# Leaving out the unread identity products on TensorE in a four-layer vision tower

**Profiler page.** One profiled execution on the slowest core, in us unless ns is written; L12 is line 12 of the kernel. 1 busy time (PEld: TensorE's weight loads), 2 busy tenths in 40 slices (PEclk: granted clock), 3 DMA queues, 4 the chain that ended last, 5 costly groups with the idle time before them and its releaser, 6 DMA issues.

```text
span 578.1 us, 11203 instructions
## 1 busy us (share of the span) xinstructions
PE 530.5 (92%) x3358; PEld 449.8 (78%) x3358; DVE 369.7 (64%) x944; ACT 280.8 (49%) x602; POOL 26.7 (5%) x33
## 2 busy tenths in 40 slices
PE   3569999999999999999999899889799998878997
PEld 2348977999999999999987679678579986556886
DVE  2668937676767676767763256577456655735686
ACT  3253422665555556666654656522355565162232
POOL 0100100000000000000000000205200001000000
PEclk9868969999999999999999999969999999988899
DMA  7100000565555555655540025200014310001463
GB/s 284 61 2 1 3 0 21 173 152 178 153 178 156 174 158 173 167 163 169 161 130 18 1 91 168 75 0 1 0 39 141 109 29 14 2 0 39 124 189 93
DMA packets 28223, 54.74 MB, mean 95 GB/s; under 512 B 3568, under 2 KB 5952, under 8 KB 28064
## 3 DMA queue, kind: packets, MB, share of 16 engines
q1 hardware_dynamic: 28192, 54.34, 31.4%
HBM read 53.86 MB, written 0.47 MB: 94 GB/s over the span
## 4 chain that ended last, share of the span: by engine, by line
PE 79%; DVE 11%; ACT 5%; DMA 3%; issue 2%; SPq 0%; POOL 0%; DVEq 0%; ACTq 0%
PE ps L314 77%; DMA cst<-in_consts 2%; ACT lnv L739 2%; DMA w_sb<-in_w 1%; DVE xn L1016 1%; ACT rstd L739 1%; DVE t L1046 1%; PE ps L394 1%; ACT qm L739 1%; ACT t L739 0%; DVE r_rank L1217 0%; DVE r_s L1216 0%; DVE r_oh L1230 0%; DVE ea L1446 0%; ACT ab L739 0%
## 5 line engine op out<-in xcount | busy, mean ns | idle before, releaser
L314 PE MATMUL ps<-xr,wr 128*128 128x260 f32 x1276 | 287.4, 340 | 0.9 <-DVE tb L1278 0.7
L314 PE MATMUL ps<-gb,w_sb 128*128 128x260 f32 x768 | 232.0, 385 | 0.5 <-DVE gb L1282 0.2
L314 PEld LDWEIGHTS ps<-xr,wr 128*128 128x128 f32 x1276 | 205.7, 191 | 29.9 <-issue 3.9
L739 ACT ACTIVATE ab<-ps,w_sb 128x260 f32<-128x260 f32 x352 | 167.6, 478 | 112.5 <-PE ps L314 112.0
L1282 DVE TENSOR_TENSOR gb<-ab,cb 128x260 f32<-128x260 f32 x352 | 150.8, 429 | 96.5 <-ACT ab L739 80.6
L314 PEld LDWEIGHTS ps<-gb,w_sb 128*128 128x128 f32 x768 | 118.9, 189 | 4.5 <-DVE gb L1282 4.2
L1170 DVE TENSOR_TENSOR wr<-w_sb,wr 128x256 fp32r<-128x256 f32 (+1 forms) x96 | 42.4, 441 | 0.2
L314 PE MATMUL ps<-cst 128*128 128x252 f32 x134 | 34.1, 386 | 0.7 <-DVE t L1401 0.6
L1163 DVE CAST wr<-w_sb 128x256 fp32r<-128x256 f32 (+1 forms) x96 | 28.7, 299 | 4.3 <-DMA w_sb<-in_w 2.7
L314 PEld LDWEIGHTS ps<-cst 128*128 128x128 f32 x134 | 24.6, 192 | 5.1 <-DVE t L1401 1.0
L739 ACT ACTIVATE ab<-ps 128x260 f32<-128x260 f32 x34 | 13.2, 389 | 28.3 <-PE ps L314 28.2
(11 more groups left out here) (234 smaller groups left out, 502.0 us busy)
## 6 DMA issues: line engine op xcount, KB each, us to landing
cb<-gate_rows SPq DMA_DIRECT2D x88, 260.0 KB, 3.2
w_sb<-in_w SPq DMA_DIRECT2D x72, 257.0 KB, 2.7
w_sb<-in_w SPq DMA_DIRECT2D x8, 514.0 KB, 3.6
w_sb<-in_w SPq DMA_DIRECT2D x16, 192.0 KB, 2.4
mats<-in_mats SPq DMA_DIRECT2D x1, 1280.0 KB, 10.8
cst<-in_consts SPq DMA_DIRECT2D x1, 942.0 KB, 9.4
mats<-in_mats SPq DMA_DIRECT2D x1, 832.0 KB, 6.6
xp<-in_patches SPq DMA_DIRECT2D x1, 512.0 KB, 7.4
```

The lines of the kernel that those rows point to most:

```text
L314: return nc.tensor.matmul(o, lhsT, rhs, start=start, stop=stop, **kw)
L739: return nc.scalar.activation(o, i, f, **kw)
```

**Starting point.**

| what | value |
|---|---|
| time, median of 3 | 574.31 us |
| span of the profiled execution (its own time) | 578.1 us |
| TensorE matmul busy | 530.5 us (92%), 3358 instructions |
| TensorE weight load busy | 449.8 us (78%) |
| VectorE busy | 369.7 us (64%) |
| ScalarE busy | 280.8 us (49%) |
| GpSimd busy | 26.7 us (5%) |
| chain that ended last | TensorE 79%, VectorE 11%, ScalarE 5%, DMA 3%, issue 2% |

**Task.**

```python
h = embed(x)                                   # (8, 64, 128), two noisy linears, gate, projection, positions
h = concatenate([cls_tok, h], axis=1)          # (8, 65, 128)
h = h + attn0(layernorm(h)); h = h + moe0(layernorm(h))    # 64 experts in 8 groups, top 2 and top 2, hidden 256
h = h + attn1(layernorm(h)); h = h + moe1(layernorm(h))    # linear attention; 8 experts, top 1, hidden 256
h = h + attn2(layernorm(h)); h = h + moe2(layernorm(h))    # flow attention; 8 experts, top 2, hidden 512
h = h + attn3(layernorm(h)); h = h + moe3(layernorm(h))    # decayed linear attention; 16 experts, top 3, gated, one shared
```

**Patch.**

`keep_clock` and all its calls are taken out: 2 products in each of the nine normalizations `ln(1)` to `ln(9)`, 1 ahead of layer 0's output projection, the `fill` counts of each routing (20, 3, 5 and 8 products in layers 0 to 3) and 1 more in layer 3's, 5 and 4 in the layer 2 attention, and 2 in the layer 3 attention: 67 products. The output doesn't depend on them.

```diff
--- before.py
+++ after.py
@@ -319,12 +319,6 @@
                     last = mm(ps[:, 2 * k + a, 0:HALF], lhsT, src[:, a * HALF:(a + 1) * HALF], start, stop)
                 return last
 
-            def keep_clock(n):
-
-
-                for _ in range(n):
-                    mm(ps[:, 7, HALF:BANK], const("ident"), cst[:, 0:BANK - HALF])
-
             def halves(k, lhsT, src, ready):
 
                 for a in range(2):
@@ -338,8 +332,6 @@
                 for a in range(2):
                     pe.wait_ge(S["ln_squared"], 2 * k + a + 1)
                     mm(ps[:, 2 + a, 0:HALF], const("mean"), sq[:, a * HALF:(a + 1) * HALF]).then_inc(S["ln_var"], 1)
-                if k > 0:
-                    keep_clock(2)
 
 
             pe.wait_ge(S["ld_patch"], 16)
@@ -432,7 +424,6 @@
                 last.then_inc(ready, 1)
 
             to_features(S["a0_ytok"], S["a0_yT"])
-            keep_clock(1)
             pe.wait_ge(S["a0_yF"], 1)
             halves(1, mat("a0q"), t[3], S["a0_out"])
 
@@ -446,7 +437,6 @@
                 last.then_inc(rt["logits"], 1)
                 if m.gated:
                     shared_hidden(src)
-                keep_clock(m.fill[0])
 
                 pe.wait_ge(S["x_split"], 2 * m.layer + 2)
                 pe.wait_ge(rt["logits_read"], m.layer + 1)
@@ -456,9 +446,7 @@
                         pe.wait_ge(rt["shared_a"], 1)
                     first(m, 0, 0, s)
                 if m.gated:
-                    keep_clock(1)
                     pe.wait_ge(rt["shared_g"], 2)
-                keep_clock(m.fill[1])
                 pe.wait_ge(rt["gates"], m.layer + 1)
                 for k in range(NT):
                     last = nc.tensor.transpose(ps[0:m.E, 4 + k // 4, (k % 4) * TT:(k % 4 + 1) * TT],
@@ -466,10 +454,8 @@
                 last.then_inc(rt["turned"], 1)
                 for s in range(before_gates, m.early):
                     first(m, 0, 0, s)
-                keep_clock(m.fill[2])
                 pe.wait_ge(rt["rows"], m.layer + 1)
                 spread(m, 0)
-                keep_clock(m.fill[3])
                 if m.gated:
                     for a in range(2):
                         mm(ps[:, 6 + a, 0:HALF], ws_sb[:, 2 * D:3 * D], gb[:, 2 + a, :], True, False)
@@ -652,7 +638,6 @@
             pe.wait_ge(S["a2_sig"], 2)
             shifted(2, 2, xr).then_inc(S["a2_ks"], 1)
             pe.wait_ge(S["a2_einp"], 2)
-            keep_clock(5)
             for dlt in range(1, H):
 
                 pe.wait_ge(S["a2_vsplit"], 2)
@@ -665,7 +650,6 @@
                 if dlt + 2 < H:
                     shifted(2 * ((dlt + 1) % 2), dlt + 2, xr).then_inc(S["a2_ks"], 1)
             pe.wait_ge(S["a2_t"], 2 * H)
-            keep_clock(4)
             pe.wait_ge(S["a2_r"], 1)
             halves(2, mat("a2o"), t[5], S["a2_out"])
 
@@ -711,8 +695,6 @@
                     mm(ps[:, 7, 0:HALF], const("blk_one"), t[4][:, b * HALF:(b + 1) * HALF]).then_inc(S["a3_den"], 1)
                 if b == HB - 1:
                     pe.wait_ge(S["a3_den_out"], 2)
-                if b in (HB - 1, HB):
-                    keep_clock(1)
                 pe.wait_ge(S["a3_att"], b + 1)
                 if b == 0:
                     pe.wait_ge(S["a3_vm"], 1)
```

**Effect.** The edit cost 3.7% of the run time.

Without the 67 products the kernel takes 594.92 us, the median of four executions from 594.41 to 595.49; the kernel before took 574.48 us beside it. The ratio is 1.0371, with a 95% interval of 1.0346 to 1.0397: slower by 20.4 us. A few executions of these kernels took over 1.5% longer than the fastest of their kind (one of before here, 587.59 us); they count in the medians and not in the ratios.

A forecast was written before the change was run, and what follows sets the result against it. TensorE was taken to bound the expert loops, VectorE and ScalarE chains the stages between. New clock falls of about +21 us less 3 us of overshoots gave +18 us: 592 us, between 580 and 608 us.

The forecast's parts named there:

- The sign, the place and the size: Whole kernel: slower, through clock falls at routing, normalizations and attention, by +18 us; slower by over 0.5% given 0.90.
- almost idle for over 6 us: Layer 0's routing: without the products TensorE barely works, so its experts' first pass should start at 1.2 GHz, not 2.4.
- hardly any of the 34.1 us of removed products: All 67 products: almost none of their TensorE time lies on the path; layer 0's longest block runs beside VectorE's gate chain.
- The ceiling for one fall: Clock fall at 524 to 528 and the next three stretches: 5.1 us of lost TensorE work, the most one costs.
- 2.5 us as the mean: Each new clock fall: the average cost assumed, less than the most where another engine is the limit.
- Seven to nine new ones: New falls after layers 0-2 routing, layers 1-3 normalizations, twice in layer 2 attention, at layer 3 attention's end: about +21 us.
- the sum of +21 us: All new clock falls together, seven to nine at a mean of 2.5 us, before the 3 us gain is subtracted.
- The 3 us to be gained from overshoots: At some 25 places a product overshoots by at most half its length, 0.1 to 0.3 us: about 3 us gained.

**Why the prediction held as a whole, and which of its terms did not.**

**The main cause.** The kernel became 20.4 us slower (574.48 to 594.92 us) because TensorE's granted clock now falls to 0.50 of full speed (1.2 GHz for 2.4) in the chain of normalization and routing ahead of a layer's experts, where TensorE has waits that the products used to fill, and is still there when the experts begin, a stage that TensorE alone limits. The experts of layers 0 and 1 took 208.24 and 29.10 us at a granted clock of 1.00 before, and 213.47 and 35.29 us at 0.97 and 0.79 after, though they lost three products and one. With the 37 routing products put back and the other 30 left out the kernel took 579.45 us: 15.5 of the 20.4 us are the routings'. With all 67 products in place but only 8 columns wide instead of 252, so with every instruction and weight load kept, it took 594.26 us: the loss isn't in the order or the number of the instructions. With the twenty of layer 0's routing alone put back its experts took 208.26 us again, and layer 1's stayed at 34.85.

**The sign, the place and the size.** The prediction said 592 us, with the clock as the cause and the routing and the start of the experts as the main place; all three hold. In layer 0 it expected TensorE to be almost idle for over 6 us and the clock to fall by that. The wait for the gates is 5.44 us, and the fall begins ahead of it: the granted clock was 0.86 from 80 to 84 us and 0.50 from 84 on, and the wait begins at 88. With the products of the normalizations alone put back it began in the wait (0.82 from 88 to 92 us), and the experts still took 212.61 us. It said that hardly any of the 34.1 us of removed products lay on the path. That holds: the transposes of layer 0's gates begin 0.06 us after VectorE's last gate operation has ended before, and 0.05 us after the change, though 6.54 us of products were taken out ahead of them.

**The ceiling for one fall was too low.** The prediction took 5.1 us, the clock lost in the one fall that the kernel before shows at the start of layer 3's experts, as the most that one costs, and 2.5 us as the mean, for which it had no row; eight falls at that price are 20 us, not 21. Layer 1's stretch from the gate transposes to the end of its experts went from 29.10 to 35.29 us, 6.2 us; layer 0's from 208.24 to 213.47, 5.2 us, with 0.6 us more in its routing. The new falls are longer than the one that served as the measure: the clock was below full from 84 to 108 us and from 336 to 352 us, against 528 to 540 in the kernel before. The clock lost in layer 1's is 4 x (0.07 + 4 x 0.50 + 0.06) = 8.5 us over the stretches from 332 to 356, of which 6.7 us (with 0.5 in the normalization and routing ahead) became time.

**The falls were taken as equal.** Seven to nine new ones were counted, two of them in the layer 2 attention and one at the end of the layer 3 attention, at the same mean. The layer 2 attention took 43.78 us before and 43.93 after: its clock was low for a part of it in both (0.88 and 0.87 on the mean). With the twelve attention products alone put back the kernel took 593.48 us, 1.4 us less than without any, and with the eighteen of the normalizations alone 592.48 us, 2.4 us less. In the two traces the normalization, routing and experts of layers 0, 1 and 2 account for 6.1, 6.7 and 3.7 of the 18.6 us between them, and the attention stages of layers 2 and 3 for 0.15 and 0.4. So a few large falls carry the loss. That the sum of +21 us came out so near is luck in part: a price too low for the large falls met a count with too many paying places in it.

**The 3 us to be gained from overshoots aren't there.** Where the clock stayed at full speed before and after, the time can be compared directly: the layer 1 attention with the normalization ahead of it took 22.36 us in both traces, with two products fewer, and the normalization after it 4.01 and 4.00 us. The whole of layer 1's normalization and routing, up to the transposes of the gates, took 7.01 us with its four products at a clock of 1.00, 6.99 with the normalizations' products alone and 7.00 with the routings' alone, both at 1.00; layer 2's took 13.34 us with four, and 13.33 at a clock of 0.90 with none (the attention's alone put back). Where the clock is full, a product ahead of a wait delayed nothing that can be measured. That they delay nothing at the low clock isn't shown: with the routings' products alone put back, layer 3's normalization and routing took 15.24 us at a clock of 0.66, and 14.61 at 0.73 in the kernel after. Without the term of 3 us the sum of the prediction would have been 595 us.

**Layer 3 can't be settled from the two traces.** Its experts took 51.11 us before and 51.82 after, both with a fall. But with the routing products back and all others out they took 46.60 us, with layer 0's twenty out and the rest in 47.68 us, at clocks of 1.00 and 0.99; with no routing product of full width in layer 3 they took 51.2 to 52.0 us in every trace. So the products there seem to be worth up to 4.5 us in executions in which they hold the clock, and the profiled execution of before, at 578.1 us, was one in which they didn't. It was 5.6 us longer than the median execution of before, which is why the two traces differ by 15.4 us only and the medians by 20.4; layer 3's fall would explain most of that, though no trace of a typical execution of before shows it. Of 14 further executions of before, eleven spanned 570.8 to 576.9 us at a mean granted clock of 0.955 to 0.970, and three 584.3 to 585.1 us at 0.941 to 0.945; the profiled one had 0.955. Where their falls lie was not recorded.

**Clock lost and time lost.** The Trainium skill, "TensorE: Matmul & The Clock Gate", Part 1 (The HAM clock gate), states two rates, 1.2 and 2.4 GHz, of which the lower is the default that activity releases. This case agrees: over the stretches that lie wholly within a fall the granted clock is 0.50. In the section on HAM oscillation of the same page of the Trainium skill the penalty is the throttled time x (1 - 1.2/2.4). As an estimate by that page of the Trainium skill the falls of layers 0 and 1 would cost 11.9 us (4 x (0.14 + 5 x 0.50 + 0.34), from 80 to 108 us) and 8.5 us; measured, with the normalization ahead included in both, were 6.1 and 6.7 us. That sum of the Trainium skill is an upper bound here, since TensorE waits for VectorE in a part of the fall, all of the 4 us from 88 to 92 in layer 0.

**What to carry to other kernels.**

Before removing work that nothing reads, look at what runs after the wait it stood in: idle time on TensorE was free here only where what follows isn't limited by TensorE's clock. Judge it stage by stage at equal boundaries, with the granted clock beside the busy time; a stage whose clock stays at full speed (22.36 us, twice) shows at once what the work itself cost. And put such products where a long wait ends in a long stage of dense matmuls (37 of them gave 15.5 us back here), rather than evenly (the other 30, put back in two groups, gave 2.4 and 1.4).

**What the runs showed of the hardware that had not been expected.**

The clock came back late. In layer 1 after the change TensorE was busy for 3.92, 4.00 and 4.00 of 4 us in the three stretches from 340 to 352 us, and the granted clock was 0.50 in all of them, and 0.94 in the next (the kernel after):

```profile
340.00:344.00 4.00, 3.92 (x10) 2.17 (x9) 1.84 (x6) 1.42 (x4) 0.00 (x0) 0.50 0.42 97
344.00:348.00 4.00, 4.00 (x12) 2.60 (x10) 0.23 (x1) 1.25 (x3) 0.00 (x0) 0.50 0.12 44
348.00:352.00 4.00, 4.00 (x15) 3.50 (x15) 1.82 (x5) 0.96 (x2) 0.00 (x0) 0.50 0.23 67
352.00:356.00 4.00, 4.00 (x25) 3.64 (x24) 2.26 (x6) 2.34 (x5) 0.00 (x0) 0.94 0.35 81
```

A busy TensorE in the profile doesn't vouch for its clock: with the 8-column products the profile shows it busy for all of the 4 us from 88 to 92 us, with 24 instructions, at a granted clock of 0.59 (that kernel's stretch):

```profile
88.00:92.00 4.00, 4.00 (x24) 4.00 (x23) 3.79 (x9) 0.11 (x1) 0.00 (x0) 0.59 0.01 4
```

And the same instructions meet a fall in one execution and none in another: layer 3's experts took 51.11 us in the trace of the kernel before and 47.68 us with only the products of layer 0's routing left out, far ahead of them; and the layer 1 attention took 24.05 us at a clock of 0.93 in one of eight traces, that with layer 0's routing products alone put back, and 22.36 us in the seven others.
